# A layered cross-attention and expert kernel: key units in one step, a reordered opening, shared weight split, two queues for the last loads

**Profile.** One profiled execution on the slowest core, in us unless ns is written; L12 is line 12 of the kernel. 1 busy time (PEld: TensorE's weight loads), 2 busy tenths in 40 slices (PEclk: granted clock), 3 DMA queues, 4 the chain that ended last, 5 costly groups with the idle time before them and its releaser, 6 DMA issues.

```text
span 1421.5 us, 23320 instructions
## 1 busy us (share of the span) xinstructions
PE 1310.3 (92%) x7218; PEld 1092.3 (77%) x7218; DVE 1021.2 (72%) x2213; ACT 813.9 (57%) x2023; POOL 677.5 (48%) x703
## 2 busy tenths in 40 slices
PE   5988999998799999989999789999988999999994
PEld 3546888886588888777888478888867788888884
DVE  7787666576787878755556577878888887876753
ACT  6744222333566666774222567776777778777353
POOL 1010555553344444426651245666567767665443
PEclk9997999999999999999999999999999999999997
DMA  6221545553200000011110395000120001114283
GB/s 226 89 97 50 165 162 176 188 178 97 74 9 23 9 15 1 1 43 34 51 44 7 110 335 178 1 1 28 33 82 31 31 31 52 39 36 181 80 295 119
DMA packets 68499, 121.02 MB, mean 85 GB/s; under 512 B 6900, under 2 KB 36232, under 8 KB 67883
## 3 DMA queue, kind: packets, MB, share of 16 engines
q1 hardware_dynamic: 66139, 115.51, 24.8%
q0 software_dynamic: 2256, 4.24, 0.8%
HBM read 82.56 MB, written 39.12 MB: 86 GB/s over the span
## 4 chain that ended last, share of the span: by engine, by line
PE 64%; DVE 14%; issue 7%; ACT 6%; POOL 5%; DMA 2%; SPq 0%; POOLq 0%; ACTq 0%; DVEq 0%
PE ps L1381 9%; PE ps L1515 8%; PE ps L1488 7%; PE ps L1533 6%; PE ps L1325 6%; PE ps L1466 6%; PE ps L1395 5%; PE ps L1498 4%; PE ps L1186 3%; PE ps L1341 3%; PE ps L1477 3%; POOL urs L937 3%; DVE usum L2915 2%; ACT probs L2121 1%; DMA rows_out<-tile_y,tile_to 1%
## 5 line engine op out<-in xcount | busy, mean ns | idle before, releaser
L944 POOL TENSOR_TENSOR probs<-probs,prec 128x512 f32<-128x512 f32 x192 | 202.4, 1054 | 304.9 <-DVE prec L2947 304.8
L2121 ACT ACTIVATE probs<-ps,nmax 128x256 f32<-128x256 f32 x384 | 178.8, 472 | 200.1 <-DVE nmax L2940 200.0
L1488 PE MATMUL ps<-k_feat,q_feat 128*128 128x256 f32 x768 | 198.2, 381 | 2.7 <-ACT q_feat L2112 1.9
L1515 PE MATMUL ps<-probs_t,v_tok 128*128 128x256 f32 x768 | 197.8, 380 | 0.2 <-ACT ob L2140 0.2
L937 POOL TENSOR_TENSOR urs<-uve,neg_half 128x4 f32<-128x4 f32 x136 | 136.9, 1007 | 55.0 <-DVE uve L2916 44.1
L1488 PEld LDWEIGHTS ps<-k_feat,q_feat 128*128 128x128 f32 x768 | 137.0, 191 | 16.7 <-issue 3.5
L2940 DVE TENSOR_REDUCE nmax<-ps 128x2 f32<-128x512 f32 x192 | 131.3, 684 | 22.7 <-PE ps L1488 20.0
L1498 PE MATMUL ps<-ident,probs 128*128 128x128 f32 x768 | 116.6, 274 | 26.1 <-ACT probs_t L2130 24.5
L1515 PEld LDWEIGHTS ps<-probs_t,v_tok 128*128 128x128 f32 x768 | 131.0, 191 | 10.6 <-ACT probs_t L2130 0.4
L1498 PEld LDWEIGHTS ps<-ident,probs 128*128 128x128 f32 x768 | 91.3, 140 | 61.5 <-issue 33.2
L2130 ACT ACTIVATE probs_t<-ps 128x512 f32<-128x512 f32 x192 | 115.4, 601 | 0.9 <-PE ps L1498 0.9
(11 more groups left out here) (419 smaller groups left out, 3666.4 us busy)
## 6 DMA issues: line engine op xcount, KB each, us to landing
rows_in<-zero_rows SPq DMA_DIRECT2D x3, 5200.0 KB, 35.3
tile_w<-in_l3f_w SPq DMA_DIRECT2D x21, 385.5 KB, 6.5
w<-in_l1f_w SPq DMA_DIRECT2D x24, 256.0 KB, 4.9
spread_w<-we_dram SPq DMA_DIRECT2D x16, 384.0 KB, 3.6
kv_cross<-kv_out SPq DMA_DIRECT2D x20, 256.0 KB, 2.0
kv_first<-kv_out SPq DMA_DIRECT2D x16, 256.0 KB, 2.0
spread_w<-we_dram SPq DMA_DIRECT2D x16, 256.0 KB, 4.0
w<-in_l2f_w SPq DMA_DIRECT2D x8, 512.0 KB, 3.5
```

The source lines that it names most:

```text
L944: pool.tensor_tensor(p3, p3, spread(prec[g % 3][:, :], [P, TB, S]), ALU.mult)\
L1488: mm = pe.matmul(ps[g % 2][:, j * S:(j + 1) * S], q_feat[:, h, j * P:(j + 1) * P], k_feat[:, kv, :], start=True, stop=True)
L1515: mm = pe.matmul(ps[6][:, 0:S], v_tok[:, tb, kv * P:(kv + 1) * P], probs_t[g % 2][:, tb, :], start=tb == 0, stop=tb == TB - 1)
L2121: ins = act_e.activation(probs[g % 4][:, j, :], ps[g % 2][:, j * S:(j + 1) * S], ACT.Exp, bias=nmax[g % 3][:, j:j + 1], accum_out=psums[g ...
```

**Timings so far.**

| | us |
|---|---|
| median of 3 runs | 1426.86 |
| lowest, highest | 1421.34, 1429.49 |
| the profiled execution's own time | 1423.35 |
| its span in the trace | 1421.5 |
| TensorE busy | 1310.3 (92%) |
| VectorE busy | 1021.2 (72%) |
| ScalarE busy | 813.9 (57%) |
| GpSimd busy | 677.5 (48%) |

**Task.**

```python
x = x + jnp.tanh(g_xattn[2]) * _L2_xattn_ref(_layernorm(x, axis=-1), ctx_2048, ...)
x = x + jnp.tanh(g_ffn[2]) * _L2_ffn_ref(_layernorm(x, axis=-1), ...)
...
# _L2_xattn_ref: 16 query heads of 128, 4 key heads
q = (hidden_states @ Wq + bq).reshape(b, s, NH, HD).transpose(0, 2, 1, 3)
k = (encoder_hidden_states @ Wk + bk).reshape(b, se, NKV, HD).transpose(0, 2, 1, 3)
v = (encoder_hidden_states @ Wv + bv).reshape(b, se, NKV, HD).transpose(0, 2, 1, 3)
q = _rmsnorm(q, qn_w)
k = _rmsnorm(k, kn_w)
scores = jnp.einsum('bhsd,bhed->bhse', q, k) * scale
```

**Patch.** Six places are edited. In the opening of the third attention both key units of the first batch stand at step -7 instead of -8 and -7, and one cross key product stands at step -5 instead of -4. The vector engine computes the low part of the first query block (`source_low`) ahead of the moments of batches 2 and 3 instead of behind them. Of the first expert's weight block in slot 0, GpSimd splits only the first half; the high part of the second half is written by ScalarE and the low part by VectorE. Of the eight last loads, the odd ones are issued by ScalarE instead of SyncE.

```diff
-        opening = {"rms": (("k", 0, -8, -7), ("q", 0, -5, -4)) + plan["rms"][2:],
+        opening = {"rms": (("k", 0, -7, -7), ("q", 0, -5, -4)) + plan["rms"][2:],
...
-KV_LATE_AT = ((-6, -4, -3), (-5, -4, -4, -3, -3, -2))
+KV_LATE_AT = ((-6, -5, -3), (-5, -4, -4, -3, -3, -2))
...
 def load_got():
-                for t in range(NT):
+                for t in range(0, NT, 2):
                     sp.dma_start(got[t // 2][:, t % 2, :, :], rows_out[...]).then_inc(got_loaded(t)[0], 16)
...
-                def first(i, slot):
+                def first(i, slot, end=n13):
-                    for at0 in range(0, n13, HALF):
+                    for at0 in range(0, end, HALF):
...
-                    first(0, 0)
+                    first(0, 0, HALF)
                     first_split()
                     first(0, 1)
...
             run(attention(L2X, high_self))
             centre_part(SECOND_LN, 3, h_tok)
+            act_e.wait_ge(layer_done, 5)
+            act_e.wait_ge(fs["l2f"]["w13_in0"], 16)
+            act_e.activation(w13_hi[0][:, HALF:2 * HALF], w13[0][:, HALF:2 * HALF], ACT.Copy).then_inc(scalar_hi, 1)
             second_copy(3, ps[5])
...
+            for i in range(4):
+                act_e.wait_ge(y_put[i], 16 * ((TILES + 3 - i) // 4))
+            for t in range(1, NT, 2):
+                act_e.dma_start(got[t // 2][:, t % 2, :, :], rows_out[...]).then_inc(got_loaded(t)[0], 16)
...
                 part_moments(FIRST_LN, 1)
-                part_moments(FIRST_LN, 2)
...
             def late_norms(k, t):
-                if t == -8:
-                    part_moments(k, 3)
                 if k == FIRST_LN and t in (-8, -4, -3, -2):
                     b = max(0, t + 5)
                     v.wait_ge(part_out, k * B + b + 1)
                     v.tensor_tensor(source_low(b), ...).then_inc(h_split, 1)
+                if k == FIRST_LN and t == -8:
+                    part_moments(k, 2)
+                if t == -8:
+                    part_moments(k, 3)
...
             v.tensor_scalar(var_eps[:, :], rsum[:, :], 1e-6, None, ALU.add).then_inc(ln_var, B)
+            v.wait_ge(scalar_hi, 3 + QUERY_PIECES[1] - QUERY_PIECES[0])
+            v.wait_ge(fs["l2f"]["w13_in0"], 16)
+            v.tensor_tensor(w13_lo[0][:, HALF:2 * HALF], w13[0][:, HALF:2 * HALF],
+                            w13_hi[0][:, HALF:2 * HALF].bitcast(F32), ALU.subtract)
             second_low(3)
```

More of the change, by code:

```diff
@@ L2360, in _ @@
                     tile_out(j - 3)
+            for i in range(4):
+                act_e.wait_ge(y_put[i], 16 * ((TILES + 3 - i) // 4))
+            for t in range(1, NT, 2):
+                act_e.dma_start(got[t // 2][:, t % 2, :, :], rows_out[t * P * CHOICES:(t + 1) * P * CHOICES, :].rearrange(
+                    "(p k) d -> p k d", k=CHOICES)).then_inc(got_loaded(t)[0], 16)
         @block.vector
```

**Estimate beforehand.** The tensor engine was taken to bound the kernel (92% busy), so only idle at three seams could pay: 1.8 + 2.2 + 0.5 + 0.5 = 5 us of 1426.86 us. Predicted 1421.5 us, between 1416 and 1427.5 us.

**Outcome.** The edit hardly moved the run time (-0.2%).

| | before | after |
|---|---|---|
| median | 1424.6 us (20 runs) | 1422.66 us (20 runs) |
| lowest, highest | 1421.34, 1429.49 us | 1419.96, 1425.08 us |
| ratio, 95% interval | | 0.998 [0.9972, 0.9989] |
| profiled execution: own time, span | 1423.35, 1421.5 us | 1422.54, 1420.7 us |

What follows compares the result with a forecast made beforehand.

Steps and rivals of the forecast that it cites:

- The split before the experts: Before the experts: with the second half on scalar and vector engines, the last tokens' low part ends last; 2.2 us back.
- The 0.5 us for the clock: Matmuls behind the weight split: a shorter gap might keep the higher clock; counted at only 0.5 us.
- The opening of the third attention: Attention opening: of 6.07 us of tensor engine waits, 1.8 us come back through earlier low part, key units and cross product.
- its way to a slower end: Opening: longer idle and shared bank hold the lower clock, 0.2 us more over some 50 matmuls; 10 us, ending at 1432 us.
- The low part ahead of the moments: Attention opening: first query block's low part starts about 2 us sooner, but alone buys little, since the next wait stays.
- The second key turn's wait for the first one's copy: Attention opening: two key turns share one bank and step, so the second waits about 1.5 us.
- The last loads on two queues: Kernel end: two queues halve the issuing of eight loads, but the bytes stay; 0.5 us back.
- What was missing in the sum: Between the seams: the long stretches were taken to stay as they are, with no give-back counted.

**Why the time fell by 2.8 us, and where the prediction was wrong.**

The main cause of the measured gain, as far as the traces place it, is the earlier start of the experts of the third feed-forward block. The first expert matmul used to wait 2.96 us for GpSimd, which split both halves of the first weight block in turn; with the second half given to the scalar and vector engines the wait is 0.99 us. In all five traces that have this edit the matmul starts 1.9 to 2.0 us sooner against the attention before it than in the kernel before; in the second trace of the kernel before and in the one with the edit undone it starts where it did, to 0.1 us. By times alone the edit is not told from nothing: with it alone the kernel took 1424.16 us (ratio to before 0.9993, interval 0.9983 to 1.0003), and with everything but it 1423.72 us (0.9991, 0.998 to 1.0002). It is the traces that place the gain; that this edit makes up most of the 2.8 us is not shown by a time.

- **The split before the experts.** It was forecast at 2.2 us, ending on the low part of the last tokens, and 0.5 us more from the clock. The first was nearly right in size, 1.9 to 2.0 us, and right in what ends last. What it lacked is that this low part runs beside GpSimd's split of the first half. With the edit it took 1.48 to 1.62 us, in the kernel before 1.17 us, and elsewhere in the same traces 0.69 us; in all eight traces it ended 0.55 us after GpSimd's operation, which itself went from 1.27 to 1.60 us. The Trainium skill ("SBUF — State Buffer", section "Who interferes with whom") says that a vector operation with two operands in SBUF contends with a GpSimd operation that reads SBUF; the trace agrees, with 1.17 to 1.62 us here against 0.69 us elsewhere. The 0.5 us for the clock is not a constant: of the first expert matmuls 7 to 15 took over 0.41 us each, as at the lower clock, with the edit, and 10 to 13 without it. The whole seam gave 2.77 us in one trace of the changed kernel and 1.59 us in the other, and 0.59 us with the edit undone.
- **The opening of the third attention.** This is one of the two steps that failed. It was forecast that of three waits, 6.07 us in all, 1.8 us come back, since with both key units in one step the tensor engine meets the turn of the second batch's tokens without a wait for the keys. It does, and the third wait (1.65 us, for the query copy) is gone too, but these tokens are not ready: the scalar engine begins to write them at 348.23 us in the kernel before and at 349.69 us in the changed one, whose execution came there 1.47 us later, so at the same moment. The idles of 2.02 and 2.40 us, with matmuls between, became one of 3.81 us. In it the granted clock fell to half, and the product behind it took 3.62 us instead of 1.88 us. The opening gave 0.50 and 0.88 us in the two traces. With 28 small matmuls put into that idle, and nothing else changed, the clock stayed at full, and the opening gave 2.48 us. So the lower clock cost 1.6 to 2.0 us there, more than what was missing of the 1.8 us. That kernel took 1420.42 us (ratio to before 0.9962, interval 0.9948 to 0.9977), but its gain is not the opening's alone, as it also lost nothing in the tail that is told of below. The prediction named this clock as its way to a slower end, at 10 us; the mechanism was there, at a fifth of that price, since the clock was low only from about 350 us to 356 us at most. The Trainium skill ("TensorE: Matmul & The Clock Gate", section "What's actually happening") says that the clock follows how busy the engine has lately been, and that the same kernel shows different numbers of slow matmuls from run to run; the trace agrees, with the low clock to about 356 us in one trace of the changed kernel and to about 354 us in the other.
- **The low part ahead of the moments.** The low part of the first query block now stands ahead of two sets of row moments. That this alone buys little was right: with the key plan and the cross product put back and the low part left ahead, the opening came out within 0.02 us of the kernel before. The wait it removed, 2.02 us, was added to the next one, which went from 2.40 us to 4.70 us.
- **The second key turn's wait for the first one's copy.** Both key turns share one bank and one step. Forecast about 1.5 us; it was 1.22 us in the first trace of the changed kernel and 1.51 us with the idle filled.
- **The last loads on two queues.** Forecast 0.5 us. From the start of the last row scatter to the end the five traces with two queues take 14.29 to 14.68 us, the three with one queue 14.92, 15.78 and 15.83 us: 1.1 us between the means, and 0.58 us between the first traces of the two kernels. Issuing eight loads took 3.65 us on one queue, and four on each 1.8 us. The first pair does not land sooner: the first add starts 5.95 to 6.13 us after that scatter with two queues, and 5.56 to 5.64 us with one. The gain comes behind it: after the first pair the adds waited for later loads 0.18 to 0.51 us with two queues, and 1.29 to 1.97 us with one. By the means the term was too small. The Trainium skill ("DMA: Bandwidth & Descriptors", section "Issuing engines are not separate DMA queues") says that a second issuing engine saves only the time of issuing; the trace agrees, as the 1.1 us saved lie within the 1.85 us by which the issuing is shorter.
- **What was missing in the sum.** This is the other step that failed: the long stretches between the seams were taken to stay as they are, and nothing was counted for giving back. The changed kernel lost 0.45 and 1.11 us between these experts and 1300 us, and 1.13 and 1.26 us between 1300 and 1400 us, where nothing is edited: more than the opening fell short by. In the tail of the last experts, from 1330 to 1350 us, the five traces with a part of the change and no filled idle lose 2.68 to 2.79 us to a lower clock (0.62 or 0.63 against 0.81 from 1328 to 1337 us, and 0.50 to 0.73 against 1.00 from 1346 to 1349 us), and both traces of the kernel before lose nothing there. The mean granted clock on record points the same way, though it does not say where in the kernel: it was 0.981 or 0.982 in 11 of 29 runs of the kernel before, and in none of the 24 runs with the split alone or with everything but the split. So the loss goes with the change in these runs, but no single edit is shown to be its cause: two kernels without an edit in common have it, and the one with all edits and the filled idle has not. Why it comes stays open.

The sum of 5 us was too high against 2.8 us measured (1.6 to 4.0 us). The opening gave 0.9 to 1.3 us less than its term, and 1.6 and 2.4 us were given back behind the seams. That the predicted 1421.5 us lies only 1.2 us under the median is in part luck: it started from 1426.86 us, the median of three runs (less 5 us that is 1421.9 us), and the median of 20 runs of the kernel before is 1424.6 us. The start was 2.3 us too high and the gain 2.2 us too large.

**What to carry to other kernels.**

Before counting a removed wait as gain, ask what the engine meets next, and read in the trace when that is ready: two short waits with work between them can merge into one long one, and on the tensor engine the long one can also halve the clock for the work behind it (3.62 us for a product of 1.88 us). Where such an idle cannot be removed, small matmuls whose result nobody reads are worth trying: here they gave back 1.6 to 2.0 us in the opening. For effects of one or two microseconds in 1400, compare the start of the same instruction in two traces, stretch by stretch, and take a second trace of each kernel before a loss is put down to the change.

**What the runs showed of the hardware.**

- In the kernel before, idles of 2.02 and 2.40 us with six matmuls between them already brought the granted clock to 0.50 at 352 to 354 us; in the first trace of the changed kernel one idle of 3.81 us kept it at 0.50 from 350 to 356 us; with small matmuls in the idle it stayed at 1.00.
- A subtraction of two tensors of 128x512 on the vector engine took 0.68 to 0.69 us in seven places and 1.17 to 1.62 us in the one where GpSimd worked on a low half of the weights beside it; in eight traces it ended 0.55 us after GpSimd's operation.
- A stretch that no edit touches (1330 to 1350 us) came out in one of two ways in eight traces of six kernels: within 0.3 us of the first trace, at a mean clock of 0.81 from 1328 to 1337 us, or 2.68 to 2.79 us slower, at 0.62 to 0.63; both traces of the kernel before were of the first kind and both of the changed one of the second.
- The first 340 us, the same work in all of these kernels, differ by up to 2.07 us between traces, and by 1.25 us between two of the same kernel.
